# In the banded stage, the products with the values stand ahead of the projection block in each third of a unit

**Trace summary.** One profiled execution on the slowest core, in us unless ns is written; L12 is line 12 of the kernel. 1 busy time (PEld: TensorE's weight loads), 2 busy tenths in 40 slices (PEclk: granted clock), 3 DMA queues, 4 the chain that ended last, 5 costly groups with the idle time before them and its releaser, 6 DMA issues.

```text
span 3125.0 us, 52320 instructions; the slowest of 8 cores (3110.3 to 3125.0 us)
## 1 busy us (share of the span) xinstructions
PE 2785.5 (89%) x14752; PEld 1223.5 (39%) x14752; DVE 1764.5 (56%) x3648; ACT 2028.7 (65%) x2564; POOL 745.2 (24%) x1035
## 2 busy tenths in 40 slices
PE   4889898989898989797999968999999998599999
PEld 2433343334333433333444423444444442244444
DVE  4756766676667666554454433666666655244543
ACT  2579999999899999992554533455555554145455
POOL 2310101010101010214232310233333322343431
PEclk9999999999999999998999988999999995699999
DMA  8300000000000000801532330111101001303231
GB/s 198 107 22 6 9 6 9 6 9 6 10 6 9 6 9 6 157 33 43 129 108 95 106 118 19 33 32 40 33 32 40 25 13 40 126 21 115 96 114 75
DMA packets 73423, 161.77 MB, mean 52 GB/s; under 512 B 8640, under 2 KB 42304, under 8 KB 73024
## 3 DMA queue, kind: packets, MB, share of 16 engines
q1 hardware_dynamic: 67392, 138.50, 13.0%
q0 software_dynamic: 5760, 19.93, 3.9%
HBM read 126.02 MB, written 50.33 MB: 56 GB/s over the span
## 4 chain that ended last, share of the span: by engine, by line
PE 72%; ACT 11%; DVE 7%; issue 5%; DMA 2%; POOL 1%; SPq 0%; ACTq 0%; DVEq 0%; POOLq 0%
PE psum L614 11%; PE psum L651 10%; ACT pt L910 9%; PE psum L672 7%; PE psum L705 7%; PE psum L695 7%; PE psum L772 4%; PE psum L753 3%; PE psum L837 3%; PE psum L762 2%; PE psum L798 2%; PE psum L794 2%; PE psum L684 2%; PE psum L513 2%; PE psum L816 2%
## 5 line engine op out<-in xcount | busy, mean ns | idle before, releaser
L910 ACT ACTIVATE pt<-psum 128x1024 bf16<-128x1024 f32 (+3 forms) x1152 | 1041.7, 950 | 74.4 <-PE psum L614 62.7
L614 PE MATMUL psum<-QB,KB 128*128 128x512 bf16 (+3 forms) x2304 | 647.7, 363 | 90.4 <-ACT pt L910 79.4
L651 PE MATMUL psum<-pt,VB 128*128 128x512 bf16 (+3 forms) x2304 | 646.2, 362 | 62.8 <-DVE accs L1131 45.5
L1116 DVE TENSOR_SCALAR pt<-pt 128x1024 bf16<-128x1024 bf16 x896 | 421.2, 482 | 356.6 <-ACT pt L910 354.3
L948 ACT ACTIVATE hid<-psum,b_s 128x512 bf16<-128x512 f32 x512 | 349.8, 688 | 341.6 <-PE psum L695 334.8
L1346 POOL TENSOR_TENSOR atn<-accs,lnd 64x512 bf16<-64x512 f32 x128 | 165.8, 1295 | 1071.9 <-ACT lnd L923 1048.3
L1226 DVE TENSOR_REDUCE mx<-psum 128x1 f32<-128x384 f32 (+2 forms) x512 | 254.8, 539 | 233.8 <-PE psum L798 215.1
L614 PEld LDWEIGHTS psum<-QB,KB 128*128 128x128 bf16 x2304 | 182.9, 97 | 426.3 <-issue 350.5
L651 PEld LDWEIGHTS psum<-pt,VB 128*128 128x128 bf16 x2304 | 216.3, 97 | 310.5 <-issue 110.8
L1014 ACT ACTIVATE pc<-psum 128x1024 bf16<-128x1024 f32 (+2 forms) x192 | 190.4, 991 | 201.8 <-PE psum L820 201.7
L695 PE MATMUL psum<-pl,W_v 128*128 128x512 bf16 x1024 | 304.2, 379 | 1.9 <-DVE pl L1165 1.9
(11 more groups left out here) (116 smaller groups left out, 3641.4 us busy)
## 6 DMA issues: line engine op xcount, KB each, us to landing
xa<-x SPq DMA_DIRECT2D x32, 512.0 KB, 5.4
att<-aD SPq DMA_DIRECT2D x16, 1024.0 KB, 7.5
xr<-x SPq DMA_DIRECT2D x32, 512.0 KB, 7.8
x2D<-xr SPq DMA_DIRECT2D x32, 512.0 KB, 2.7
xc<-x2D SPq DMA_DIRECT2D x32, 512.0 KB, 3.7
xr<-x2D SPq DMA_DIRECT2D x32, 512.0 KB, 7.0
out<-xr SPq DMA_DIRECT2D x32, 512.0 KB, 2.7
aD<-atn SPq DMA_DIRECT2D x64, 128.0 KB, 1.8
```

What stands on the lines that cost most here:

```text
L614: ins = e.matmul(bank((g % 2) * 2 + h, o, 512), KB[s][h][:, u * 128:u * 128 + 128], QB[s][h][:, c * 512 + o:c * 512 + 512], start=True, st ...
L651: ins = e.matmul(bank(4 + h, o, 512), VB[p // 2 % 2][:, vo + h * 64:vo + h * 64 + 128], pt[(g - LAG) % 6][:, h * 512 + o:h * 512 + 512], s ...
L910: e.activation(out=pt[g % 6][:].rearrange("p (h j) -> p h j", h=2)[:, :, o:512], in_=psum[:, (g % 2) * 1024:(g % 2) * 1024 + 1024] .rearra ...
L1116: e.tensor_scalar(out=pg, in0=pg, scalar1=P_HI, scalar2=P_LO, op0=ALU.min, op1=ALU.max).then_inc(sem["pt_rdy"], 1)
```

**Timings so far.**

- time, median of 3 runs: 3126.11 us
- time of the profiled execution: 3126.53 us
- its span, slowest core: 3125.0 us
- TensorE busy (matmul): 2785.5 us, 89% of the span
- ScalarE busy: 2028.7 us, 65%
- VectorE busy: 1764.5 us, 56%
- GpSimd busy: 745.2 us, 24%
- share of the chain that ended last: TensorE 72%, ScalarE 11%, VectorE 7%
- mean granted TensorE clock, core 7 (slowest): 0.963 of full speed

**Computes.**

```python
# x: (8, 4096, 1024), one sequence of 4096 rows per core
x = x + attn_a(layernorm(x))   # causal, latent keys and values, 16 heads
x = x + ffn(layernorm(x))      # low-rank: U1, V1, gelu, U2, V2
x = x + attn_b(layernorm(x))   # banded, below
x = x + ffn(layernorm(x))

def attn_b(x):                 # D_HEAD = 64, 16 heads
    q, k, v = (x @ w.T + b for w, b in ((q_w, q_b), (k_w, k_b), (v_w, v_b)))
    scores = q @ k.T / 8
    masked = (col > row) | (row - col >= 256)
    attn = softmax(where(masked, -inf, scores))
    return (attn @ v) @ o_w.T + o_b
```

**Change tried.** In each third of a unit, the call that issues the products with the values of the third before stands ahead of the projection block, and, in the second third, ahead of the maxima of row tile 2. Nothing else differs: the lists of the other engines, the buffers and the semaphores are as they were.

```diff
                     scores(n, i)
                     if n + 2 < NPC:
                         maxima(n + 2, (0, 1, 3)[i])
+                    if n or i:
+                        values(*divmod(n * 3 + i - 1, 3))
                     for u in WS[n][i]:
                         side = aside(*u, side)
                     if n + 2 < NPC and i == 1:
                         maxima(n + 2, 2)
-                    if n or i:
-                        values(*divmod(n * 3 + i - 1, 3))
             values(NPC - 1, 2)
```

**Outcome.** Run time went up by 8.1%.

| | before | after |
|---|---|---|
| time, median | 3126.96 us (4 runs) | 3385.11 us (4 runs) |
| ratio, 95% interval | | 1.0814 (1.078 to 1.0847) |
| time of the profiled execution | 3126.53 us | 3381.5 us |
| its span, slowest core | 3125.0 us (core 7) | 3379.9 us (core 2) |
| span of core 1 | 3120.5 us | 3377.7 us |

The kernel is slower by 258 us, or by 8.1% in the ratio. The trace of the slowest core after lacks 279 of its 14752 matmul records, so both kernels are read on core 1, where none is missing and the span grows by 257.2 us, as the time does.

What follows compares the result with a forecast made beforehand. TensorE was taken to bound the banded stage, busy 484 of 500 us. Before 3126, plus 147 for the wait, 15 for the maxima and 80 for the clock, gave 3368, so 3370 us, range 3285 to 3430.

Steps and rivals of the forecast that it cites:

- The wait: Banded stage: TensorE stands still for VectorE's division, 2.7 to 2.9 us more in 42 units, 2.1 in 14: 147 us.
- the 14 units with a block of values: Banded stage: ScalarE has no eviction ahead of the reciprocal there, so an estimated 2.1 us more in each.
- The maxima: Banded stage: maxima of tile 2 stand closer to those of tile 3, which share banks: some 15 us more.
- The clock: Projection behind each wait: lowered clock, 3.46 us instead of 1.89, in nearly all of 56 units: 80 us more.
- The last chunk: Last chunk of the banded stage: has no blocks and hardly changes.
- The other side: Reciprocal 2 us sooner in all units, gap about 0.8 us, clock not lowered: near 3170 us; chance of same 0.04.

**Why the prediction was right.**

**The cause.** The loss of 258 us is a chain of other engines' work that ended while TensorE was busy before and that TensorE now waits for, with a lowered clock behind most of the waits. Time without work accounts for 165.9 us of it and longer matmuls for 81.9 us, in the stretch that holds nearly all of the seven chunks with projection blocks; the rest of the stage adds 9.3 us. The first products of a unit write the two PSUM banks which the division of the unit before must have read. The change puts them ahead of the second third's projection, 1.89 us of matmuls that needed none of this. With that third alone put back, the kernel took 3138 us; with that third alone changed, 3354 to 3365 us; the full change takes 3385.

**The wait.** The prediction worked from one unit before: projection ends, ScalarE evicts it and takes the reciprocal, VectorE divides, 4.27 us in all; TensorE comes to the products 2.9 us before that is done. The trace after shows 3.0 to 3.3 us in units whose first block is of keys or queries (4.30 us from projection to division in the unit followed) and 2.48 us in those with a block of values. In total the waits grew by 144.0 us by name, and by 150.5 us with two that the trace puts down to GpSimd's cut, which ended 0.1 us behind the division; 147 was forecast.

In the 14 units with a block of values the path was another than the prediction's. It gave them 2.1 us, since there ScalarE takes the reciprocal without an eviction ahead of it. The reciprocal was indeed early, 1.6 to 2.0 us before the division began; but VectorE's list has the maxima of the second third ahead of the division, and with 1.02 us for these and 1.40 us for the division TensorE waited 2.48 us. The prediction also counted 56 units; the first has no division to wait for, so there are 55.

**The maxima.** Those of two row tiles share banks and stand closer now. The prediction took 15 us; measured 15.9 us.

**The clock.** It took 1.57 us for the projection behind each wait, 80 us in all, from one place in the trace before. Matmuls took 81.9 us more. That the totals agree so well is in part luck: only 45 of the 54 blocks behind a wait were slow, by some 63 us together (1.4 each, counted from the trace), and the other 19 us lie in matmuls around those blocks, which the forecast had left out. That the wait is what lowers the clock was shown by filling it with 10 or 12 useless matmuls: 3303 us, 82 us faster, with the granted clock at 0.99 and the block behind at 1.89 us.

The Trainium skill, in "TensorE: Matmul & The Clock Gate" (A second HAM failure mode: psum-queue depth-cycling), says of one kernel that frequent short idle times between groups of matmuls made the clock swing between its two levels, while a matmul at the high level kept its length of 379 ns. These traces agree: 379 ns is the mean of a projection matmul before, and after the change two blocks of one unit took 3.16 and 1.89 us.

**What was missed.** 3370 us was forecast, 3385 measured. The last chunk, said hardly to change, takes 5.9 us more (75.2 instead of 69.3). Without a block there, the products still stand ahead of the maxima of row tile 2: TensorE waits 14.3 us for the division in six units, where it had waited 2.0 us for it and 6.5 us for the maxima. No run was spent on this chunk.

**The other side.** The strongest objection was that the last products of a unit, done sooner, would let the reciprocal start some 2 us sooner and leave a gap of 0.8 us. In the units with keys or queries this does not happen, since ScalarE's list puts the eviction first; 4.30 us from projection to division is about what it was (4.27). In the units with values it does happen, and the gap is 2.48 us all the same, since VectorE takes the second third's maxima before it divides. In most of the others VectorE was idle for the reciprocal for only 0.4 to 0.9 us, so an earlier reciprocal alone would have left an estimated 2.5 us there too. With the full change and, beside it, ScalarE's reciprocal moved ahead of its eviction and VectorE's division ahead of those maxima, the wait was 0.67 us in odd pairs, but the kernel still took 3220 us, 3.0% over the one before: 36.5 us of waits for the maxima, 29.7 us for GpSimd's cut and 28.9 us for the division were left, beside 16.3 us for the maxima and 7.8 us for the division before the change; and the matmuls were busy 20.8 us longer.

The Trainium skill, in "Perfetto Trace Analysis" (Optimization Strategy), reads one gap that keeps coming back on the engine that ought to be full as a possible lack of buffers. This trace agrees in the pattern: 54 gaps of 2.48 to 3.29 us, each ahead of the products into the same two banks. More banks for them were not tried.

**What to carry to other kernels.**

On an engine that works its list in order, a block of work without open waits is what hides another engine's chain. Before moving a waiting operation ahead of such a block, follow the chain that frees its buffer to its end, through the list of each engine on it as well as through what it waits for (here VectorE's maxima ahead of its division), and set that time beside the time at which the engine would now arrive: the difference is paid in every round, and work locked behind it is not done meanwhile. If the engine is TensorE, look in the same trace for a gap of that size and read the matmuls behind it, since here a third of the loss (82 of 258 us) was clock and not wait.

**What the runs showed of the hardware that was not expected.**

- Work that nobody needs made the changed kernel faster: 143 us of added matmuls took 82 us off, since they kept the granted clock at 0.99 instead of 0.88.
- A wait much shorter than those of this change is enough at times: with the division's chain shortened, the trace has 26 waits of 1.33 to 1.67 us, and 14 of the blocks behind them took over 2.2 us. With only the second third changed, 38 of 54 blocks behind waits of 2.48 to 2.94 us did, with the full change 45 of 54. The same wait of 3.0 us is followed by a block of 1.89 us in one unit and of 3.5 us in another of one trace, so its length alone does not decide.
